# Issuing the stack copies of the first sequence from two queues, SyncE's and ScalarE's, instead of SyncE's alone

## The chip, the cores and the metric

The kernel runs on the eight cores of one Trainium2 chip. Each core works on its own four sequences; nothing is exchanged between cores. The metric is the device time of the slowest core in microseconds (us); lower is better. A core has five engines with an instruction stream each: TensorE (PE, with its weight loads as PEld), VectorE (DVE), ScalarE (ACT), GpSimd (POOL) and SyncE (SP), which here only issues transfers. Every stream runs in the order in which it was written, and the engines wait for one another through semaphores. Transfers (DMA) are issued by an engine's instruction stream and then run beside it.

## What is computed

One layer of a small language model: token embedding, attention, and a feed-forward part with a shift along the sequence. There are 32 sequences of 512 tokens, 256 channels, 16 heads of 16.

```python
h = tok(x)                          # three tables of width 256, 64, 16, each with its projection to 256
h = h + attn(layernorm(h))          # q, k, v with biases, rope on q and k, causal softmax, projection
h = h + ffn(layernorm(h))
# attn:
q, k, v = heads(wq, bq), heads(wk, bk), heads(wv, bv)
q, k = rope(q), rope(k)
att = softmax(where(causal, q @ k.T * scale, -inf))
y = (att @ v) @ wp.T + bp
# ffn, x1 is x shifted by one token:
xr, xk = mu_r * x + (1 - mu_r) * x1, mu_k * x + (1 - mu_k) * x1
out = sigmoid(xr @ W_r.T) * (relu(xk @ W_k.T) ** 2 @ W_v.T)
```

## The kernel before

A core handles its sequences 0 to 3 one behind the other, but the steps of neighbouring sequences are woven into each other. Each engine has a list of units in `ORDER`, written "step.key": "E2.1" is step E2 of sequence 1, and for attention units such as "M0.5" the key counts groups of four heads, four to a sequence, so M0.0 to M0.3 belong to sequence 0. The lists are fixed tables; an engine takes its units in exactly that order. Units of TensorE carry the PSUM slot that they write ("@A", "@B", "@C", "@L"); a slot is used again only when the unit that reads it out has done so (semaphore `emptied`).

The steps that matter here:

- gather and E: GpSimd gathers 128 table rows of 336 floats with an indirect DMA; TensorE transposes them (E0 to E3, line 478), and ScalarE copies the result from PSUM to embT (line 639).
- h0, h1: the embedding projections (line 489), copied out by ScalarE (line 647).
- s10, p10, n10 and s11, p11, n11: layer norm of the two token halves: statistics on VectorE, scale and shift on GpSimd, the normalised xn on ScalarE (line 731). x0, x1: xn transposed on TensorE (line 499), then split in a high and a low part by ScalarE (line 654) and VectorE (line 889).
- R0, I0, R1, I1: the two half-tiles of q and k for the heads of c = 0 and c = 1 (line 511); VectorE adds the bias and multiplies with cosine and sine (line 902), the add units join the two halves.
- hi0, hi1 on ScalarE (line 669): the rotated q and k are rounded to qk_hi. lo0, lo1: the rest goes to qk_lo (line 765).
- sh0, sl0, sh1, sl1 on SP (line 340): the copies from qk_hi and qk_lo into the two stacks qs and ks, from which the score matmuls read. A head's query and key are laid one above the other three times (hi with hi, hi with lo, lo with hi), so each c needs eight copies of qk_hi and four of qk_lo, 128 KB each, 16 partitions by 4 x 512 floats. The copies for j = 0 and j = 1 are the two halves of the rotation. Their landing counts up `hi_in[c]` and `lo_in[c]`.
- M0 to M5: scores for the row maxima on TensorE (line 426; the tiles with several head pairs begin at line 416), reduced on VectorE (lines 834 and 830). M0 waits for all twelve copies of its c. T: the maxima transposed (line 467), rounded by ScalarE (line 632) and copied by SP into the stacks (mh, ml, line 351).
- U: scores with the maxima subtracted (line 443), exponentiated by ScalarE (line 620); V: probabilities times values (line 457).
- wrest on ScalarE (line 739): four conversions of weights. "loadrest" on SP brings these weights; it waits for the fourth gather of sequence 0.

ScalarE's list around the place of the change reads, for sequence 0 and the start of sequence 1: hi0.0, E2.1, E3.1, wrest.0, h0.1, h1.1, E1.2, v1.0, E3.2, n10.1, E0.2, x0.1, E2.2, hi1.0, n11.1, h0.2, h1.2, x1.1, T.0. TensorE's reads: bias.0@A, R1.0@C, h1.1@A, E1.2@C, v1.0@L, E3.2@C, I1.0@B, E0.2@L, x0.1@A, E2.2@C, h0.2@L, M0.0@A, M1.0@B, h1.2@C, M2.0@A, M3.0@B, x1.1@C, M4.0@A, M5.0@B, v0.1@L, M0.1@B, T.0@C. Slot C is thus used by E2.1, then by R1.0, and later by h1.2, then by x1.1.

Of the kernel before, what the change touches and what calls it, by code (L numbers as in the profile page):

```python
# [21 lines left out]
TB = T // P  # L22
TH = T // 2
KC = C // P
HG = 4
# [69 lines left out]
    ),  # L95
    "act": (
# [13 lines left out]
    ),  # L110
    "dve": (
# [55 lines left out]
def tower(nc, ids, table, w_tok, w_qkv, b_qk, w_p, b_v, b_p, w_r, w_k, w_v, mu, cos_sin, consts, out):  # L167
    with ExitStack() as ctx:
# [126 lines left out]
        def bank(step, key, e=0):  # L295

            return ps[SLOT[step, key]][:, e, :]


        def sync_part(sp, item, key):  # L300
            b = G = key
# [17 lines left out]
                    sp.dma_start(ks[R64 * e + KQK:R64 * e + R64, :, :].bitcast(F32), neg.unsqueeze(1).to_broadcast([2, HP, T])).then_inc(neg_in, 16)  # L319
            elif item[:2] in ("sh", "sl"):  # L320

                c, part = int(item[2]), int(item[1] == "l")
                if b == 0:
                    sp.wait_ge(stack_set, 2)
                if part == 0:
                    sp.wait_ge(qk_hi_done, KC * b + c + 1)
                else:
                    sp.wait_ge(qk_lo_done, KC * b + c + 1)

                if b > 0:  # L330
                    last = NG * (b - 1) + 2 * c + 1
                    sp.wait_ge(filled, max(place(f"M{k}", last) for k in range(NM)))
                    sp.wait_ge(filled, max(place(f"U{k}", last) for k in range(NE)))
                src = (qk_hi, qk_lo)[part]
                for k in range(3):
                    for s, (stack, of) in enumerate(((qs, Q_PART[k]), (ks, K_PART[k]))):
                        if of != part:
                            continue
                        for j in range(2):
                            sp.dma_start(stack[2 * k + j:P:8, HG * c:HG * c + HG, :].bitcast(F32),  # L340
                                         src[R64 * s:R64 * s + R64, c, j, :].bitcast(F32)).then_inc((hi_in, lo_in)[part][c], 16)
# [53 lines left out]
            if (v := TURN[unit]) > 0:  # L395
                pe.wait_ge(emptied[SLOT[unit]], v)

        def tensor_part(pe, item, key, *_):
            b = G = key
            g = G % NG  # L400
            if item[0] == "M":
# [167 lines left out]
            elif item in ("k0", "k1"):  # L569
# [5 lines left out]
                for c in range(KC):  # L575
                    for m, (w, x, k) in enumerate(products):
                        mm = pe.matmul(bank(item, key)[:, TH * c:TH * c + TH], w[:, k, P * c:P * c + P], x[:, k, TH * u:TH * u + TH],
                                       start=(m == 0), stop=(m == len(products) - 1))
                mm.then_inc(filled, 1)
            elif item == "warm":  # L580


# [13 lines left out]
        @block.tensor
        def _(pe):
            pe.wait_ge(warm_set, 1)
            for unit in ORDER["pe"]:
                tensor_part(pe, *unit)  # L600


        def scalar_part(act, item, key):
# [60 lines left out]
            elif item[:2] == "hi":  # L664
                c = int(item[2])
                act.wait_ge(rope_sum, 2 * (KC * b + c + 1))
                if b > 0:
                    act.wait_ge(hi_in[c], 16 * 8 * b)
                act.activation(qk_hi[:, c], rot[0][:], ACT.Copy).then_inc(qk_hi_done, 1)  # L669
            elif item in ("Z0", "Z1"):  # L670
                c = int(item[1])
                act.wait_ge(filled, place(item, b))
# [46 lines left out]
                act.wait_ge(lo_done[n]["k"][u], turn(b) + 1)  # L719
                act.activation(mix_k[n][:, :, TH * u:TH * u + TH], mix_r[n][:, :, TH * u:TH * u + TH], ACT.Square).then_inc(sq_done[n][u], 1)  # L720
            elif item[0] == "n":

                j, u = int(item[1]) - 1, int(item[2])
                x, to = (h, xn) if j == 0 else (h1[own(b)], gate[own(b)])
                act.wait_ge(ln_shift[j], TB * b + 2 * u + 2)
                if b > 0 and j == 0:
                    act.wait_ge(filled, place(f"x{u}", b - 1))
                elif turn(b) > 0:
                    act.wait_ge(stored, 32 * b)
                for tb in (2 * u, 2 * u + 1):  # L730
                    act.activation(to[:, tb, :], x[:, tb, :], ACT.Identity, bias=ln[j]["shift"][:, tb:tb + 1],
                                   scale=ln[j]["rstd"][:, tb:tb + 1]).then_inc(ln_out[j][u], 1)
# [87 lines left out]
        def vector_part(dve, item, key):  # L820
# [257 lines left out]
```

## Time and profile before

| | us |
|---|---|
| median of 3 runs | 299.12 (298.47 to 299.37) |
| the profiled execution | 296.25 |
| its span, first to last instruction, slowest core (core 0) | 294.5 |
| spans of the eight cores | 290.5 to 294.5 |

| engine | busy us | share of the span |
|---|---|---|
| TensorE | 255.5 | 87% |
| VectorE | 211.2 | 72% |
| ScalarE | 173.5 | 59% |
| GpSimd | 167.4 | 57% |

The profile is that of core 0 in one execution. Times in it count from the core's first instruction. A busy share is a mean over the whole span; a stage can have another limit. Issuing a DMA is not counted as busy time of the engine that issues it. It stands in the timeline as a row of that engine's queue, "SPq" for SyncE. Neighbouring rows of one engine overlap a little, since an engine takes up the next instruction while the last one drains.

### The profile page before, as it was taken

To read this page: it belongs to the slowest core of one execution; us is meant where nothing else is said; L and a number is where in the kernel's file an instruction comes from. 1 tells how busy PE (TensorE), PEld (TensorE's weight loads), DVE (VectorE), ACT (ScalarE), POOL (GpSimd) and SP (SyncE) were. 2 spreads that over 40 slices of the span, in tenths; PEclk is the share of its full clock that TensorE was granted. 3 is DMA by queue.
4 is the path that set the end of the run, shared out by engine and by line. 5 is a ranking of instruction groups with operands and counts; after the bars stand their busy time and mean duration, and the time that the engine had idled before them with its cause. 6 is when DMAs were issued, how large, how long until landed. Compare 5 with 4: busy or idle time off the path is not lost.

```text
span 294.5 us, 5957 instructions; the slowest of 8 cores (290.5 to 294.5 us)
## 1 busy us (share of the span) xinstructions
PE 255.5 (87%) x2018; PEld 170.6 (58%) x2018; DVE 211.2 (72%) x531; ACT 173.5 (59%) x276; POOL 167.4 (57%) x211
## 2 busy tenths in 40 slices
PE   7077799898988989998899999998799998888884
PEld 3055578565444445466665686663547655557873
DVE  6026376899977866887788879977776977366774
ACT  1035356437385486466689765758736687875671
POOL 4624456955638627353787488276754884657310
PEclk9759999999999978999999999999669999999799
DMA  6987569731019325222411341251242121000013
GB/s 125 196 84 179 44 73 216 122 102 52 4 39 186 85 56 182 60 55 68 152 28 40 126 125 60 73 179 46 60 138 75 31 87 40 2 2 0 2 36 107
DMA packets 19571, 24.58 MB, mean 83 GB/s; under 512 B 6837, under 2 KB 10806, under 8 KB 19542
## 3 DMA queue, kind: packets, MB, share of 16 engines
q1 hardware_dynamic: 18774, 21.46, 25.9%
q0 software_dynamic: 768, 2.75, 9.5%
q8 instruction: 16, 0.26, 0.4%
q14 instruction: 13, 0.11, 0.1%
HBM read 7.42 MB, written 2.20 MB: 33 GB/s over the span
## 4 chain that ended last, share of the span: by engine, by line
PE 44%; DVE 14%; DMA 14%; ACT 9%; issue 6%; POOL 6%; SPq 5%; ACTq 0%; DVEq 0%; POOLq 0%
PE ps_pv L457 6%; SPq L340 5%; PE ps_L L566 4%; DMA emb<-in_table,row_id 4%; DMA qs<-qk_lo 4%; PE ps_L L511 4%; ACT probs L620 3%; DVE rot L902 3%; DMA inv_rows<-inv_dram 3%; DVE ps_B L834 2%; PE ps_A L489 2%; DMA inv_dram<-inv_sums 2%; PE ps_C L443 2%; PE ps_B L426 2%; POOL ln_rstd L1001 2%
## 5 line engine op out<-in xcount | busy, mean ns | idle before, releaser
L981 POOL TENSOR_SCALAR_AFFINE_SELECT probs<-probs 128x512 f32<-128x512 f32 x64 | 40.5, 647 | 44.6 <-ACT probs L620 44.5
L457 PE MATMUL ps_pv<-probs,vx 128*17 128x128 f32 (+3 forms) x512 | 46.0, 456 | 1.2 <-POOL probs L981 0.7
L620 ACT ACTIVATE probs<-ps_C 128x1024 f32<-128x1024 f32 (+2 forms) x35 | 29.3, 837 | 8.0 <-PE ps_C L443 7.8
L620 ACT ACTIVATE probs<-ps_B 128x1024 f32<-128x1024 f32 (+2 forms) x32 | 28.6, 893 | 8.3 <-PE ps_B L443 8.3
L620 ACT ACTIVATE probs<-ps_A 128x1024 f32<-128x1024 f32 (+2 forms) x29 | 26.4, 911 | 10.0 <-PE ps_A L443 9.9
L834 DVE CUSTOM_DVE_ANT_0 ps_A<-ps_A,cst 128x512 f32<-128x512 f32 (+1 forms) x46 | 28.1, 653 | 4.5 <-PE ps_A L426 4.5
L834 DVE CUSTOM_DVE_ANT_0 ps_C<-ps_C,cst 128x512 f32<-128x512 f32 (+1 forms) x44 | 26.9, 653 | 4.5 <-PE ps_C L426 4.4
L834 DVE CUSTOM_DVE_ANT_0 ps_B<-ps_B,cst 128x384 f32<-128x384 f32 (+1 forms) x38 | 22.9, 644 | 6.0 <-PE ps_B L426 5.9
L989 POOL DMA_INDIRECT emb<-in_table,row_id x16 | 16.0, 1001 | 17.1 <-PE ps_L L478 4.9
L457 PEld LDWEIGHTS ps_pv<-probs,vx 128*17 128x17 f32 x512 | 10.1, 96 | 17.3 <-issue 7.9
L805 POOL TENSOR_TENSOR mix_lo<-mix_k,mix_hi 128x512 fp32r<-128x512 f32 x9 | 11.6, 1290 | 11.9 <-ACT mix_hi L692 5.9
L443 PE MATMUL ps_C<-qs,ks 64*128 64x128 f32 (+3 forms) x90 | 15.9, 387 | 2.4 <-ACT probs L620 2.1
L834 DVE DVE_READ_ACCUMULATOR2_ANT rowmax<- 128x1 f32 x128 | 17.8, 139 | 0.0
L902 DVE SCALAR_TENSOR_TENSOR rot<-ps_L,bqk,rope 128x512 f32<-128x512 f32 x22 | 15.5, 744 | 3.2 <-PE ps_L L511 2.6
L765 POOL TENSOR_TENSOR qk_lo<-rot,qk_hi 128x1024 fp32r<-128x1024 f32 x6 | 14.2, 2372 | 4.5 <-ACT qk_hi L669 4.5
L627 ACT ACTIVATE y_raw<-ps_pv 128x512 f32<-128x512 f32 x16 | 9.5, 596 | 11.7 <-PE ps_pv L457 11.7
L426 PE MATMUL ps_B<-ks,qs 62*128 62x128 f32 (+3 forms) x94 | 15.0, 364 | 0.5 <-DMA qs<-qk_lo 0.5
L426 PE MATMUL ps_A<-ks,qs 62*128 62x512 f32 (+3 forms) x86 | 14.6, 372 | 0.9 <-DMA qs<-qk_lo 0.6
L443 PE MATMUL ps_A<-qs,ks 64*128 64x256 f32 (+3 forms) x82 | 13.1, 364 | 1.9 <-DVE rowmax L834 0.8
L443 PE MATMUL ps_B<-qs,ks 64*128 64x256 f32 (+3 forms) x84 | 14.0, 368 | 0.5 <-DVE rowmax L834 0.5
L426 PE MATMUL ps_C<-ks,qs 62*128 62x256 f32 (+3 forms) x76 | 13.9, 398 | 0.5 <-DVE rowmax L834 0.5
L443 PEld LDWEIGHTS ps_C<-qs,ks 64*128 64x128 f32 x90 | 8.5, 203 | 9.4 <-issue 4.2
(361 smaller groups left out, 693.0 us busy)
## 6 DMA issues: line engine op xcount, KB each, us to landing
qs<-qk_hi SPq DMA_DIRECT2D x32, 128.0 KB, 2.6
ks<-qk_hi SPq DMA_DIRECT2D x32, 128.0 KB, 2.6
ks<-qk_lo SPq DMA_DIRECT2D x16, 128.0 KB, 2.6
qs<-qk_lo SPq DMA_DIRECT2D x16, 128.0 KB, 2.6
y<-y_raw SPq DMA_DIRECT2D x48, 32.0 KB
inv_rows<-inv_dram SPq DMA_DIRECT2D x12, 128.0 KB
out_h<-gate SPq DMA_DIRECT2D x6, 256.0 KB, 2.2
probs<-in_w_qkv SPq DMA_DIRECT2D x1, 768.0 KB, 6.7
```

The lines of the kernel that those rows point to most:

```text
L340: sp.dma_start(stack[2 * k + j:P:8, HG * c:HG * c + HG, :].bitcast(F32), src[R64 * s:R64 * s + R64, c, j, :].bitcast(F32)).then_inc((hi_in ...
L426: mm = pe.matmul(tiles[e][:, j, :], qs[R64 * e:R64 * e + KQK, hp, P * tb:P * tb + P], ks[R64 * e:R64 * e + KQK, hp, 0:width], start=not se ...
L443: mm = pe.matmul(bank(item, key, e)[:, width * j:width * j + width], ks[rows, hp, P * sbk:P * sbk + P], qs[rows, hp, P * sbk:T], start=(j ...
L457: mm = pe.matmul(ps_pv[32 * hd:32 * hd + D + 1, P * sbk:T], vx[par][:, sbk, HG * g + hd, :], probs[sbk][:, hd % 2, hd // 2, :], start=(sbk ...
L511: mm = pe.matmul(bank(item, key), w[:, k, col:col + P], x[:, k, :], start=(m == 0), stop=(m == len(products) - 1))
L566: mm = pe.matmul(bank(item, key)[:, C * j:C * j + C], x[:, k, P * tb:P * tb + P], w[:, k, :], start=(m == 0), stop=(m == len(products) - 1))
L620: act.activation(to, src, ACT.Exp, scale=SCALE).then_inc(emptied[SLOT[item, key]], 1)
L765: engine.tensor_tensor(qk_lo[:, c], rot[0][:], qk_hi[:, c].bitcast(F32), ALU.subtract).then_inc(qk_lo_done, 1)
L834: dve.tensor_tensor_reduce(out=src, in0=src, in1=mask[:, T - width:T], scale=1.0, scalar=LOWEST, op0=ALU.add, op1=ALU.max, accum_out=rowma ...
L902: dve.scalar_tensor_tensor(out=rot[m][:, j, :], in0=bank(item, key), scalar=bqk[:, 2 * c + j:2 * c + j + 1], in1=rope[:, m, :], op0=ALU.ad ...
L981: pool.affine_select(out=diag, in_=diag, compare_op=ALU.is_ge, fill=0.0, base=0, pattern=[[0, HG], [1, P]], channel_multiplier=-1).then_in ...
L989: pool.indirect_dma_start(out=emb[:, tb, 0:EW], out_offset=None, in_=table, in_offset=bass.IndirectOffsetOnAxis(ap=row_id[:, TB * b + tb:T ...
```

## The change

The body of sh and sl becomes a function that takes the issuing engine and the halves j to copy. For sequence 0, SP issues j = 0 alone, and ScalarE issues j = 1 in four new units: th0.0 behind hi0.0, tl0.0 behind wrest.0, th1.0 behind hi1.0 and tl1.0 behind x1.1. For sequences 1 to 3 SP issues both halves as before. The lists of the other engines are unchanged; the text of ScalarE's list is set anew because its lines are broken at other places.

```diff
     "act": (
-        "E0.0 E1.0 wqkv.0 h0.0 E3.0 E2.0 n10.0 h1.0 x0.0 E1.1 n11.0 x1.0 v0.0 E0.1 hi0.0 E2.1 E3.1 wrest.0 h0.1 h1.1 "
-        "E1.2 v1.0 E3.2 n10.1 E0.2 x0.1 E2.2 hi1.0 n11.1 h0.2 h1.2 x1.1 T.0 v0.1 n10.2 U1.0 U2.0 U0.0 v1.1 U3.0 E1.3 "
+        "E0.0 E1.0 wqkv.0 h0.0 E3.0 E2.0 n10.0 h1.0 x0.0 E1.1 n11.0 x1.0 v0.0 E0.1 hi0.0 th0.0 E2.1 E3.1 wrest.0 tl0.0 "
+        "h0.1 h1.1 E1.2 v1.0 E3.2 n10.1 E0.2 x0.1 E2.2 hi1.0 th1.0 n11.1 h0.2 h1.2 x1.1 tl1.0 T.0 v0.1 n10.2 U1.0 U2.0 "
...
+        def stack_copies(engine, c, part, b, halves):
+            if b == 0:
+                engine.wait_ge(stack_set, 2)
+            engine.wait_ge((qk_hi_done, qk_lo_done)[part], KC * b + c + 1)
+
+            if b > 0:
+                last = NG * (b - 1) + 2 * c + 1
+                engine.wait_ge(filled, max(place(f"M{k}", last) for k in range(NM)))
+                engine.wait_ge(filled, max(place(f"U{k}", last) for k in range(NE)))
+            src = (qk_hi, qk_lo)[part]
+            for k in range(3):
+                for s, (stack, of) in enumerate(((qs, Q_PART[k]), (ks, K_PART[k]))):
+                    if of != part:
+                        continue
+                    for j in halves:
+                        engine.dma_start(stack[2 * k + j:P:8, HG * c:HG * c + HG, :].bitcast(F32),
+                                         src[R64 * s:R64 * s + R64, c, j, :].bitcast(F32)).then_inc((hi_in, lo_in)[part][c], 16)
...
             elif item[:2] in ("sh", "sl"):
...
+                stack_copies(sp, int(item[2]), int(item[1] == "l"), b, (0, 1) if b > 0 else (0,))
...
+            elif item[:2] in ("th", "tl"):
+                stack_copies(act, int(item[2]), int(item[1] == "l"), b, (1,))
```

The diff also brings code that no list calls: a TensorE unit "fill" of idle matmuls, and the layer-norm step n written as a function so that VectorE could run it too (ScalarE's n units go through this function, with the same instructions). The loads of loadrest and their wait for the gather are the same in both versions.

ScalarE's stream from hi0.0 (qk_hi) on, before; the embT rows are E2.1 and E3.1, the four conversions are wrest.0, and h<-ps_B is h0.1:

```order
L669 ACTIVATE qk_hi<-rot 128x1024
L639 ACTIVATE embT<-ps_C 128x384
L639 ACTIVATE embT<-ps_L 128x384
L739 ACTIVATE wp_hi<-probs 128x512
L739 ACTIVATE wr_hi<-probs 128x512
L739 ACTIVATE wk_hi<-probs 128x512
L739 ACTIVATE wv_hi<-probs 128x512
L647 ACTIVATE h<-ps_B 128x512
```

The same place on ScalarE in the changed kernel, from hi0.0 to the first copy of tl0.0:

```order
L692 ACTIVATE qk_hi<-rot 128x1024
L314 DMA qs<-qk_hi 16x4x512
L314 DMA ks<-qk_hi 16x4x512
L314 DMA qs<-qk_hi 16x4x512
L314 DMA ks<-qk_hi 16x4x512
L662 ACTIVATE embT<-ps_C 128x384
L662 ACTIVATE embT<-ps_L 128x384
L754 ACTIVATE wp_hi<-probs 128x512
L754 ACTIVATE wr_hi<-probs 128x512
L754 ACTIVATE wk_hi<-probs 128x512
L754 ACTIVATE wv_hi<-probs 128x512
L314 DMA ks<-qk_lo 16x4x512
```

Four issues (th0.0) now stand between hi0.0 and E2.1, and two (tl0.0) between wrest.0 and h0.1.

ScalarE's stream from hi1.0 on, before; then come n11.1, h0.2, h1.2, x1.1 and T.0:

```order
L669 ACTIVATE qk_hi<-rot 128x1024
L731 ACTIVATE xn<-h,ln_shift,ln_rstd 128x256 x2
L647 ACTIVATE h<-ps_L 128x512
L647 ACTIVATE h<-ps_C 128x512
L654 ACTIVATE x_hi<-ps_C 128x2x256
L632 ACTIVATE maxT<-ps_C 16x128
```

The same place on ScalarE in the changed kernel, to the first copy of tl1.0:

```order
L692 ACTIVATE qk_hi<-rot 128x1024
L314 DMA qs<-qk_hi 16x4x512
L314 DMA ks<-qk_hi 16x4x512
L314 DMA qs<-qk_hi 16x4x512
L314 DMA ks<-qk_hi 16x4x512
L620 ACTIVATE xn<-h,ln_shift,ln_rstd 128x256 x2
L670 ACTIVATE h<-ps_L 128x512
L670 ACTIVATE h<-ps_C 128x512
L677 ACTIVATE x_hi<-ps_C 128x2x256
L314 DMA ks<-qk_lo 16x4x512
```

Four issues (th1.0) stand between hi1.0 and n11.1, and two (tl1.0) between x1.1 and T.0. On SP each of the rows `L340 DMA ... x2` of sequence 0 becomes one without the x2, at the same place.

## Rows read from the trace of the kernel before

**Rows 1.** The page, part 4: the chain that ended last, shares by line.

```profile
PE ps_pv L457 6%; SPq L340 5%; PE ps_L L566 4%; DMA emb<-in_table,row_id 4%; DMA qs<-qk_lo 4%; PE ps_L L511 4%; ACT probs L620 3%; DVE rot L902 3%; DMA inv_rows<-inv_dram 3%; DVE ps_B L834 2%; PE ps_A L489 2%; DMA inv_dram<-inv_sums 2%; PE ps_C L443 2%; PE ps_B L426 2%; POOL ln_rstd L1001 2%
```

**Rows 2.** Timeline, SP's queue: start us, us, what; first and last copies for c = 0.

```profile
40.36 1.30 SPq L340 DMA_DIRECT2D qs<-qk_hi  x2
...
47.01 1.23 SPq L340 DMA_DIRECT2D qs<-qk_lo  x2
```

**Rows 3.** Timeline, TensorE: bias.0, R1.0, E3.2, E0.2, x0.1, h0.2, M0.0, M0.2.

```profile
40.45 0.69 PE L594 MATMUL ps_A<-probs,ones_row 1*128 1x256 f32 x2
41.07 0.74 PE L511 MATMUL ps_C<-x_hi,wqkv_hi 128*128 128x512 f32 x2
...
46.88 0.49 PE L478 MATMUL ps_C<-cst,emb 128*128 128x128 f32 x3
...
48.60 0.49 PE L478 MATMUL ps_L<-cst,emb 128*128 128x128 f32 x3
49.67 0.63 PE L499 MATMUL ps_A<-cst,xn 128*128 128x128 f32 x4 [0.57 <-ACT xn L731]
...
50.46 2.76 PE L489 MATMUL ps_L<-wtok,embT 128*128 128x256 f32 x12
53.83 0.50 PE L426 MATMUL ps_A<-ks,qs 62*128 62x512 f32 x2 [0.61 <-DMA qs<-qk_lo]
...
74.00 0.50 PE L426 MATMUL ps_A<-ks,qs 62*128 62x512 f32 x2
```

**Rows 4.** Timeline, issues of other transfers: on SP's queue, then on GpSimd.

```profile
24.41 0.36 SPq L313 DMA_DIRECT2D muc<-in_mu  x1
...
50.78 0.95 POOL L989 DMA_INDIRECT emb<-in_table,row_id  x1 [0.30 <-issue]
```

**Rows 5.** Timeline, ScalarE: hi0.0, E2.1, the end of wrest.0, h0.1, n10.1.

```profile
39.21 1.06 ACT L669 ACTIVATE qk_hi<-rot 128x1024 fp32r<-128x1024 f32 x1 [5.87 <-DVE rot L759]
40.17 0.47 ACT L639 ACTIVATE embT<-ps_C 128x384 f32<-128x384 f32 x1
40.55 0.48 ACT L639 ACTIVATE embT<-ps_L 128x384 f32<-128x384 f32 x1
...
42.48 0.63 ACT L739 ACTIVATE wv_hi<-probs 128x512 fp32r<-128x512 f32 x1
44.67 0.60 ACT L647 ACTIVATE h<-ps_B 128x512 f32<-128x512 f32 x1 [1.56 <-issue]
...
48.43 1.09 ACT L731 ACTIVATE xn<-h,ln_shift,ln_rstd 128x256 f32<-128x256 f32 x2 [0.37 <-POOL ln_shift L1004]
```

**Rows 6.** Timeline, ScalarE: hi1.0, n11.1, h0.2, h1.2.

```profile
54.23 1.06 ACT L669 ACTIVATE qk_hi<-rot 128x1024 fp32r<-128x1024 f32 x1 [2.92 <-DVE rot L759]
55.41 1.09 ACT L731 ACTIVATE xn<-h,ln_shift,ln_rstd 128x256 f32<-128x256 f32 x2
56.41 0.58 ACT L647 ACTIVATE h<-ps_L 128x512 f32<-128x512 f32 x1
57.39 0.60 ACT L647 ACTIVATE h<-ps_C 128x512 f32<-128x512 f32 x1 [0.40 <-PE ps_C L489]
```

**Rows 7.** Timeline, TensorE: x1.1, first rows of M4.0 and M5.0, T.0.

```profile
58.04 0.66 PE L499 MATMUL ps_C<-cst,xn 128*128 128x128 f32 x4
58.96 0.28 PE L416 MATMUL ps_A<-mbf 64*128 64x256 bf16 x2 [0.27 <-DVE rowmax L834]
...
60.00 0.28 PE L416 MATMUL ps_B<-mbf 64*128 64x256 bf16 x2 [0.40 <-DVE rowmax L834]
...
62.44 0.22 PE L467 MATMUL ps_C<-cst,rowmax 64*16 64x64 f32 x2
```

**Rows 8.** Timeline, VectorE: the reduction of M4.0.

```profile
59.80 1.22 DVE L830 TENSOR_REDUCE rowmax<-ps_A 128x4 f32<-128x1024 f32 x1
```

**Rows 9.** Windows: stretch, its length, busy us by engine (instructions), granted clock, DMA share, GB/s.

```profile
63.00:86.00 23.00, 21.32 (x167) 12.16 (x165) 20.67 (x54) 14.39 (x22) 11.11 (x17) 1.00 0.10 31
86.00:100.00 14.00, 11.37 (x97) 6.35 (x97) 10.65 (x26) 8.77 (x12) 9.91 (x11) 1.00 0.73 148
```

**Rows 10.** Windows near the end of the span, same columns.

```profile
270.35:273.60 3.25, 0.63 (x4) 0.42 (x4) 1.40 (x3) 3.25 (x8) 1.21 (x3) 0.98 0.00 0
273.60:276.50 2.90, 2.76 (x13) 2.79 (x14) 2.52 (x6) 1.63 (x3) 1.73 (x2) 0.50 0.02 6
```

More of the change, by code:

```diff
@@ L152, in count_results @@
     for u in ORDER["pe"]:
-        if len(u) == 3:
+        if len(u) == 3 and u[2] in SLOTS:
             unit = u[:2]
@@ L320, in sync_part @@
             elif item[:2] in ("sh", "sl"):
[L322 to L341, printed above, removed]
+                stack_copies(sp, int(item[2]), int(item[1] == "l"), b, (0, 1) if b > 0 else (0,))
             elif item in ("mh", "ml"):
@@ L396, in slot_free, with tensor_part @@
                 pe.wait_ge(emptied[SLOT[unit]], v)
-        def tensor_part(pe, item, key, *_):
+        def tensor_part(pe, item, key, how=""):
             b = G = key
@@ L579, in tensor_part @@
                 mm.then_inc(filled, 1)
+            elif item[:4] == "fill":
+                if key > 0:
+                    pe.wait_ge(y_out, key)
+                for _ in range(int(how)):
+                    pe.matmul(ps_pv[:].rearrange("p (k t) -> p k t", t=P), warm[:], warm[:].unsqueeze(1).to_broadcast([P, TB, P]),
+                              start=True, stop=True, skip_group_check=True)
             elif item == "warm":
@@ L600, in _, with normalise @@
                 tensor_part(pe, *unit)
+        def normalise(engine, item, b):
+            j, u = int(item[1]) - 1, int(item[2])
+            x, to = (h, xn) if j == 0 else (h1[own(b)], gate[own(b)])
+            engine.wait_ge(ln_shift[j], TB * b + 2 * u + 2)
+            if b > 0 and j == 0:
+                engine.wait_ge(filled, place(f"x{u}", b - 1))
+            elif turn(b) > 0:
+                engine.wait_ge(stored, 32 * b)
+            for tb in (2 * u, 2 * u + 1):
+                shift, rstd = (ln[j][name][:, tb:tb + 1] for name in ("shift", "rstd"))
+                if engine is nc.scalar:
+                    step = engine.activation(to[:, tb, :], x[:, tb, :], ACT.Identity, bias=shift, scale=rstd)
+                else:
+                    step = engine.tensor_scalar(to[:, tb, :], x[:, tb, :], rstd, shift, ALU.mult, ALU.add)
+                step.then_inc(ln_out[j][u], 1)
         def scalar_part(act, item, key):
@@ L721, in scalar_part @@
             elif item[0] == "n":
[L723 to L732, printed above, removed]
+                normalise(act, item, key)
             elif item == "wqkv":
@@ L879, in vector_part @@
                 dve.tensor_scalar(mu_less[:], muc[:], -1.0, None, ALU.add).then_inc(mu_set, 1)
+            elif item[0] == "n" and item[1] in "12":
+                normalise(dve, item, b)
             elif item[0] == "s" and item[1] in "12":
```

22 rows, old and new, of the table ORDER are left out of this document.

## The prediction, made before the changed kernel ran

> **What bounds the kernel now.** The chain of work that ended last comes first: by line, SP's copy issues (SPq L340) hold 5% of the span and the landing of qs<-qk_lo another 4% [rows 1]. That is what the change cuts at, so the next view is the stretch in which sequence 0 is copied, 39 to 63 us of the trace, engine by engine. On SP's queue the twelve copies of the first half of the stacks go out one behind the other, the first at 40.36 and the last ending at 48.24 (47.01 + 1.23): 7.88 us, 0.66 us each [rows 2]. The reader should then ask who waits for them. TensorE does, once: M0.0 starts at 53.83 after an idle time of 0.61 us that the landing ended [rows 3]. Until 53.22 (50.46 + 2.76) TensorE was at work on steps that its order puts ahead of M0.0, nearly without a gap: it has one idle piece of 0.57 us before x0.1, which ScalarE ended [rows 3]. So copies that land earlier, by whatever amount, bring M0.0 forward by 0.61 us at most. The second half of the stacks (c = 1) is read first by M0.2, which runs at 74.00 with no idle time ahead of it [rows 3]. **The gain is at most 0.61 us.**
>
> **What the change moves.** Of 24 copies of sequence 0, twelve go from SP to ScalarE: th0.0 four, tl0.0 two, th1.0 four, tl1.0 two. The bytes, the sources and the counts that M0.0 waits for stay. Nothing changes for sequences 1 to 3. The loads that wait for the gathers are the same in both kernels, and the new branches "fill" and normalise on DVE are called by no entry of the order: both at nothing, since no instruction is added on any other engine.
>
> The price lies on ScalarE. The trace of before has no DMA issue on ScalarE, so I bound it by the nearest rows: 0.36 us (SP's issue of mu, the shortest) below, 0.95 us (a gather's issue on GpSimd) above [rows 4]; and less than 0.36 if ScalarE went on while it issues, which is the first rival. I take 0.66 us, since these are the same transfers with the same shape, issued by the same kind of instruction [rows 2]. Then four cost 2.63 us and two 1.31.
>
> The Trainium skill, "Advanced Engine Details and Errata", section "Sequencer Loop", speaks for the rival: while a control instruction runs in microcode, other engine instructions can be read and queued. By it ScalarE's work would go on beside the issues and the sum would be that of rival A. No row of before can show which holds on ScalarE.
>
> *Step 1, th0.0.* It stands right behind hi0.0 and waits for that step's own result, as SP's copies did: SP began at 40.36, hi0.0 ended at 40.27 [rows 2, 5]. Behind it on ScalarE are E2.1, E3.1, the four conversions of wrest.0, then h0.1. E2.1 ran at 40.17; now it can start at 40.36 + 2.63 = 42.99 and ends at 43.47 [rows 5]. Who waits for E2.1: it empties slot C, and the next user of C is R1.0 on TensorE. R1.0 began at 41.07, straight behind bias.0 [rows 3]. Now it begins at about 43.5: **+2.4 us, on TensorE itself**, an idle piece that did not exist.
>
> *Step 2, to x0.1.* From R1.0 to the end of E0.2 at 49.09 TensorE has no gap, so that end moves to 51.5 [rows 3]. x0.1 also needs n10.1, which ScalarE does behind E3.2: E3.2's matmuls end at 47.37 + 2.4 = 49.8, its eviction takes 0.48 and n10.1 1.09, so 51.4 [rows 3, 5]. x0.1 begins at 51.5 where it began at 49.67: the old idle 0.57 is used up, **+1.9**. tl0.0 (1.31) stands ahead of h0.1, which waited 1.56 us for others [rows 5]; 2.8 (E2.1's delay) + 1.31 - 1.56 is 2.6, within 0.2 of what TensorE loses anyway, so I cost it at nothing. If that cover were gone, it would cost up to 1.3.
>
> *Step 3, M0.0.* TensorE is free for it at 53.22 + 1.9 = 55.1. The copies had landed by 53.83 with one queue [rows 3]; with two the last is issued by 47.3 (SP ends its six at 44.4, ScalarE's last two come behind wrest.0, which ended at 43.11 and now ends 2.8 us later) where it ended at 48.24, so they are no later, and the wait for them is gone, and with it the gain: **+1.3** against 53.83. What is late is no longer the copies.
>
> *Step 4, th1.0.* hi1.0 ended at 55.29 [rows 6]; what it waits for on VectorE (I1.0, then x0.1, then the sums of the rotation) hangs on x0.1, so it ends at 57.2. Four issues then run to 59.9. Behind them: n11.1 (1.00), h0.2 (0.58), h1.2 (0.60) [rows 6], so slot C is empty at 62.05 and x1.1 on TensorE, which needs n11.1 and that slot, begins there instead of 58.04 [rows 7]: **+4.0**. In the meantime VectorE finishes M0.0 to M3.0, so the two idle pieces of 0.27 and 0.40 us behind x1.1 [rows 7] fall away: +3.35. From VectorE's side: M4.0's matmuls end 1.3 us after x1.1 begins, at 63.4, where its reduction began at 59.80 [rows 8]: +3.6. tl1.0 goes out by 64.6, while T.0 on TensorE, at 62.44 before [rows 7], comes not before 65.8, so it is hidden.
>
> *Step 5, what follows.* From 63 to 86 us VectorE is busy 20.67 of 23 us and TensorE 21.32 [rows 9]. All of it hangs on M4.0, M5.0 and T.0, so the whole machine starts later together, and there is no load or gather that could be overtaken. I carry **+3.4 us** to the end. The profiled execution is 296.25 us with a span of 294.5; it would become 299.65 and 297.9. The median of the runs before, 299.12, is 2.87 above that execution, and the delay is the same in both, so I forecast 299.12 + 3.4 = **302.5 us**.
>
> As a formula with the price d of one issue: each of the steps 1 and 4 puts 4d on the path, and 0.2, 0.55, 0.45 and 0.65 us of old slack are used up, so the delay is 8d - 1.85. With d = 0.36 it is 1.0 us (300.1), with 0.95 it is 5.75 (304.9). It is nothing at d = 0.23.
>
> **Rivals.** *A, not slower:* ScalarE's issues do not hold back its activations (d below 0.23 us on its instruction stream). Place: E2.1 behind th0.0. Then only the landing counts: 299.12 - 0.61 = 298.5 us. For it: nothing in the trace shows that ScalarE stops. Against it: SP's rows show each issue filling 0.66 us of its queue before the next. Chance 0.14.
>
> *B, the delay is given back:* it arises as worked out, but the idle time of TensorE later takes it up: 1.68 us from 63 to 86 and 2.63 us from 86 to 100 [rows 9]. If the larger of these absorbs it, 302.5 - 2.6 = 299.9. Against it: these are waits for VectorE, ScalarE and the next copies, which are all just as late. Chance 0.10.
>
> *C, the clock falls too:* the new idle pieces of TensorE are about 2.4 us each. Near the end of before, with 0.63 us of work in 3.25, the granted clock went to the 1.2 GHz level, and the next 2.9 us ran at 0.50 of full speed [rows 10]: about 1.4 us lost. The same once here gives 303.9. Against it: the stretches ahead of these idle pieces are full, and the other idle pieces of 0.6 us in this part left the clock whole. Chance 0.08.
>
> **How the numbers follow.** Forecast 0.68, A 0.14, B 0.10, C 0.08. What two measurements of this kernel can tell apart is about 0.3%, 0.9 us. A is a gain of 0.2%, so most of it counts as no change (0.10) and a part as faster (0.04, and 0.01 for what I did not think of). B divides into 0.06 no change and 0.04 slower; forecast and C are slower but for 0.01. So faster 0.05, no change 0.17, slower 0.78. The range goes from rival B's 299.8 to the upper bound of the issue price, 304.9, which holds C as well.
>
> **What would show it.** In the trace after: ACTq issues of 0.6 to 0.7 us between hi0.0 and E2.1; R1.0 at 43.5 with an idle piece of over 2 us that ScalarE's embT eviction ends; x0.1 at 51.5; M0.0 at 55.1 with no wait for a DMA; ACTq issues again behind hi1.0 and x1.1 at about 62, with an idle piece of over 2 us before it. The forecast is wrong if E2.1 still begins within 1 us of hi0.0's end, or if x1.1 is late as said but sequence 1's first maxima are not.

## The result, and the profile after

| | before | after |
|---|---|---|
| median, us | 298.8 (297.34 to 299.37, 4 runs) | 305.71 (304.49 to 306.47, 4 runs) |
| profiled execution, us | 296.25 | 304.49 |
| its span, slowest core, us | 294.5 | 302.7 |

The ratio is 1.0262, with a 95% interval of 1.0214 to 1.031. Some executions of any of these kernels are longer because the cores of one die of the chip run at a lower clock; the ratios leave such executions out, so they are not always the quotient of the two medians. The kernel became slower, by more than the forecast of 302.5 us and beyond the end of the range, 304.9.

The page of the changed kernel is that of its slowest core, core 5: the span, and the chain that ended last, by line.

```profile
span 302.7 us, 5961 instructions; the slowest of 8 cores (298.0 to 302.7 us)
PE ps_pv L456 8%; PE ps_L L565 5%; PE ps_L L510 5%; DMA emb<-in_table,row_id 5%; DVE rot L919 3%; ACT probs L643 3%; PE ps_L L523 2%; PE ps_C L425 2%; PE ps_A L488 2%; PE ps_C L442 2%; PE ps_A L442 2%; PE ps_B L442 2%; PE ps_B L425 2%; PE ps_A L425 2%; ACTq L314 2%
```

SP's copy issues (5%) and the landing of qs<-qk_lo (4%), which led the chain before [rows 1], are no longer among its costliest lines. In their place stands ScalarE's own issue time, ACTq L314, with 2%. The chain no longer runs through SP's copies, and the kernel is slower all the same.

Where it went is best seen on core 0, since hi0.0 starts there at 39.22 us, against 39.21 before. ScalarE's timeline after (start us, us, what; ACTq is an issue on ScalarE's stream; in brackets idle time and what ended it):

```profile
39.22 1.06 ACT L692 ACTIVATE qk_hi<-rot 128x1024 fp32r<-128x1024 f32 x1 [5.86 <-DVE rot L774]
40.36 0.62 ACTq L314 DMA_DIRECT2D qs<-qk_hi  x1
41.02 0.61 ACTq L314 DMA_DIRECT2D ks<-qk_hi  x1
41.66 0.62 ACTq L314 DMA_DIRECT2D qs<-qk_hi  x1
42.30 0.89 ACTq L314 DMA_DIRECT2D ks<-qk_hi  x1
43.29 0.49 ACT L662 ACTIVATE embT<-ps_C 128x384 f32<-128x384 f32 x1 [3.01 <-issue]
43.57 0.97 ACTq L314 DMA_DIRECT2D ks<-qk_lo  x1
...
46.13 0.59 ACT L670 ACTIVATE h<-ps_B 128x512 f32<-128x512 f32 x1
...
58.08 1.06 ACT L692 ACTIVATE qk_hi<-rot 128x1024 fp32r<-128x1024 f32 x1 [2.80 <-DVE rot L774]
59.22 0.54 ACTq L314 DMA_DIRECT2D qs<-qk_hi  x1
...
61.33 0.63 ACTq L314 DMA_DIRECT2D ks<-qk_hi  x1
62.06 1.09 ACT L620 ACTIVATE xn<-h,ln_shift,ln_rstd 128x256 f32<-128x256 f32 x2 [2.93 <-PE ps_B L425]
63.53 0.58 ACT L670 ACTIVATE h<-ps_C 128x512 f32<-128x512 f32 x1
```

E2.1 followed hi0.0 directly before, at 40.17 [rows 5]. Now it starts at 43.29, 0.10 us after the end of the last issue of th0.0 (42.30 + 0.89). n11.1 likewise starts 0.10 us after the last issue of th1.0 (61.33 + 0.63). The two issues of tl0.0 behave otherwise: the first goes out at 43.57, while E2.1 is still at work, although E3.1 and the four conversions stand ahead of it in the list. TensorE on the same core, the rows that answer to [rows 3, 7]: R1.0, h1.1, x0.1, M0.0, x1.1, the first row of M4.0, and T.0.

```profile
43.83 0.74 PE L510 MATMUL ps_C<-x_hi,wqkv_hi 128*128 128x512 f32 x2 [2.68 <-ACT embT L662]
...
45.52 4.23 PE L488 MATMUL ps_A<-wtok,embT 128*128 128x256 f32 x12
...
53.63 0.63 PE L498 MATMUL ps_A<-cst,xn 128*128 128x128 f32 x4
...
57.11 0.51 PE L425 MATMUL ps_A<-ks,qs 62*128 62x512 f32 x2
...
64.17 0.66 PE L498 MATMUL ps_C<-cst,xn 128*128 128x128 f32 x4 [2.98 <-ACT h L670]
64.76 0.28 PE L415 MATMUL ps_A<-mbf 64*128 64x256 bf16 x2
...
69.14 0.22 PE L466 MATMUL ps_C<-cst,rowmax 64*16 64x64 f32 x2
```

Both idle pieces are where the prediction put them: 2.68 us before R1.0 and 2.98 before x1.1, each ended by ScalarE emptying slot C. M0.0 no longer waits for a transfer. But h1.1's twelve matmuls took 4.23 us; twelve of the same shape took 2.76 before [rows 3]. The windows of core 0 say why (stretch, length, busy us by engine with instructions, granted clock, DMA share, GB/s):

```profile
41.00:45.00 4.00, 1.32 (x6) 0.98 (x6) 0.94 (x3) 1.71 (x4) 2.51 (x2) 1.00 0.70 124
45.00:48.50 3.50, 3.50 (x10) 2.75 (x9) 2.74 (x3) 1.72 (x4) 1.30 (x1) 0.51 1.08 219
62.00:66.00 4.00, 1.83 (x21) 1.48 (x22) 1.80 (x7) 2.65 (x5) 3.54 (x3) 0.95 0.81 172
66.00:68.00 2.00, 2.00 (x10) 2.00 (x11) 2.00 (x4) 0.00 (x0) 0.00 (x0) 0.50 0.40 128
```

Behind each idle piece TensorE on core 0 works without a gap at 0.50 or 0.51 of full speed, the 1.2 GHz level. From hi0.0 to T.1 no core ran at that level in the execution before. In the one after, every core does, for 6.8 to 13.7 us; five of the eight fall behind the first idle piece and all eight behind the second.

The table gives means over the eight cores, in us, worked out from the starts in each core's timeline of the profiled execution; T.0 is taken at ScalarE's rounding of it. It includes the experiments of the next section.

| | hi0.0 to R1.0 | R1.0 to hi1.0 | hi0.0 to M0.0 | hi1.0 to x1.1 | x1.1 to T.0 | hi0.0 to T.0 | T.0 to end |
|---|---|---|---|---|---|---|---|
| before | 1.8 | 13.1 | 14.8 | 4.0 | 4.6 | 23.6 | 229.5 |
| after | 4.9 | 14.2 | 17.9 | 6.2 | 5.9 | 31.2 | 229.4 |
| e1, TensorE kept busy | 4.9 | 13.2 | 17.2 | 6.4 | 4.0 | 28.4 | 229.1 |
| e4, activations for issues | 4.5 | 13.8 | 17.2 | 6.0 | 6.1 | 30.4 | 228.8 |
| e7, e4 with TensorE kept busy | 4.5 | 13.2 | 16.7 | 6.1 | 3.9 | 27.7 | 229.0 |
| e2b, first heads alone | 4.8 | 14.5 | 18.0 | 3.4 | 4.2 | 26.9 | 229.8 |
| e3, second heads alone | 1.8 | 13.2 | 14.4 | 6.3 | 5.6 | 26.8 | 228.9 |
| e5, issues later | 1.9 | 13.2 | 15.0 | 4.4 | 4.6 | 24.0 | 228.9 |
| e6, before, later gap filled | 1.9 | 13.3 | 15.3 | 5.2 | 4.6 | 24.9 | 227.6 |

Up to T.0 the changed kernel loses 31.2 - 23.6 = 7.6 us on the mean core; from there to the end it needs the same time as before. So, in these executions, the whole loss arises before T.0.

### The profile page after: what moved, and what is told of

It is laid out like the page before. It is cut to its first block, busy times and chain, and to the rows that moved or that the text cites. A ratio compares the mean times of both kernels' runs of the same rounds, so it can differ in the third digit from the quotient of the medians.

```text
span 302.7 us, 5961 instructions; the slowest of 8 cores (298.0 to 302.7 us)
## 1 busy us (share of the span) xinstructions
PE 262.9 (87%) x2018; PEld 176.0 (58%) x2018; DVE 211.6 (70%) x531; ACT 173.7 (57%) x276; POOL 167.1 (55%) x211
## 4 chain that ended last, share of the span: by engine, by line
PE 55%; DVE 12%; ACT 10%; DMA 8%; POOL 7%; issue 6%; ACTq 2%; POOLq 0%; DVEq 0%
PE ps_pv L456 8%; PE ps_L L565 5%; PE ps_L L510 5%; DMA emb<-in_table,row_id 5%; DVE rot L919 3%; ACT probs L643 3%; PE ps_L L523 2%; PE ps_C L425 2%; PE ps_A L488 2%; PE ps_C L442 2%; PE ps_A L442 2%; PE ps_B L442 2%; PE ps_B L425 2%; PE ps_A L425 2%; ACTq L314 2%
## 5 line engine op out<-in xcount | busy, mean ns | idle before, releaser
L849 DVE CUSTOM_DVE_ANT_0 ps_C<-ps_C,cst 128x512 f32<-128x512 f32 (+1 forms) x44 | 26.9, 653 | 4.5 <-PE ps_C L425 4.4
L780 POOL TENSOR_TENSOR qk_lo<-rot,qk_hi 128x1024 fp32r<-128x1024 f32 x6 | 14.2, 2368 | 4.6 <-ACT qk_hi L692 4.6
L425 PE MATMUL ps_B<-ks,qs 62*128 62x128 f32 (+3 forms) x94 | 15.3, 373 | 0.3 <-DVE rowmax L849 0.3
L442 PE MATMUL ps_A<-qs,ks 64*128 64x256 f32 (+3 forms) x82 | 13.1, 365 | 2.0 <-DVE maxT L857 0.8
L692 ACT ACTIVATE qk_hi<-rot 128x1024 fp32r<-128x1024 f32 x8 | 8.4, 1056 | 10.8 <-DVE rot L774 10.8
```

The costliest lines, as they stand in the source:

```text
L425: mm = pe.matmul(tiles[e][:, j, :], qs[R64 * e:R64 * e + KQK, hp, P * tb:P * tb + P], ks[R64 * e:R64 * e + KQK, hp, 0:width], start=not se ...
L442: mm = pe.matmul(bank(item, key, e)[:, width * j:width * j + width], ks[rows, hp, P * sbk:P * sbk + P], qs[rows, hp, P * sbk:T], start=(j ...
L780: engine.tensor_tensor(qk_lo[:, c], rot[0][:], qk_hi[:, c].bitcast(F32), ALU.subtract).then_inc(qk_lo_done, 1)
L849: dve.tensor_tensor_reduce(out=src, in0=src, in1=mask[:, T - width:T], scale=1.0, scalar=LOWEST, op0=ALU.add, op1=ALU.max, accum_out=rowma ...
```

## Experiments

The theory: ScalarE is held by the issues (the prediction's term), and the clock falls behind the two idle pieces of TensorE that this leaves (rival C, at a higher price). The rivals: the second queue of transfers itself does harm, or the loss is held time alone. Ratios are to the kernel before on the same chip, whose median was 297.61 us on the chip of e1 to e4 and 296.57 us on that of e2b and e5 to e7. The expected times of e1 to e4 start from 298.8 us, so they are best read as ratios to that; read so, e1 (1.0111) and e4 (1.020) came out within what the theory gave, and e3 just under it (1.0069, where 301 us would have been 1.0074).

**e1_fill_both: does the clock take a part?** In the changed kernel, idle matmuls, whose result nobody reads, run in the two places where TensorE waits.

```diff
-  E3.1@L bias.0@A R1.0@C h1.1@A
+  E3.1@L bias.0@A fill.0@12 R1.0@C h1.1@A
-  M2.0@A M3.0@B x1.1@C
+  M2.0@A M3.0@B fill.0@14 x1.1@C
```

> The changed kernel with idle matmuls on TensorE (into the PV bank, which nothing uses yet) where TensorE waits for ScalarE: 12 ahead of R1.0 and 14 ahead of x1.1. Theory A (the loss is ScalarE held for 3 us at two places, plus stretches at the 1.2 GHz level that follow the two idle pieces): the granted clock stays 1.00 from 42 to 75 us on all cores, T.0 comes 2 to 3.5 us earlier, the time falls from 305.7 to 302 to 304. Theory B (the loss is the issues alone, which are dearer than thought): the clock may stay up but the time stays at 305 to 306.5. Theory C (the copies of two queues get in each other's way): no change either.

Ratio 1.0111 (1.0028 to 1.0194), 300.5 us against 297.61. TensorE on core 0: the fillings, and R1.0 and x1.1 behind them.

```profile
40.13 2.76 PE L584 MATMUL ps_pv<-warm 128*128 128x512 bf16 x12
42.75 0.73 PE L510 MATMUL ps_C<-x_hi,wqkv_hi 128*128 128x512 f32 x2
...
51.51 0.63 PE L498 MATMUL ps_A<-cst,xn 128*128 128x128 f32 x4 [0.73 <-ACT xn L620]
...
58.98 3.19 PE L584 MATMUL ps_pv<-warm 128*128 128x512 bf16 x14
62.57 0.66 PE L498 MATMUL ps_C<-cst,xn 128*128 128x128 f32 x4 [0.39 <-ACT h L670]
```

The fillings sit where TensorE would have waited anyway; hi0.0 to R1.0 is 4.9 us with them and without them. The clock stays at 1.00 from hi0.0 to T.1 on all eight cores, and hi0.0 to T.0 shrinks from 31.2 to 28.4 us. So of the 7.6 us, 31.2 - 28.4 = **2.8 us are the clock**, and 28.4 - 23.6 = **4.8 us are time in which ScalarE was held**. This split is that of the mean core in one execution of each kernel. By the times of the slowest core the clock's part is 1.5% (1.0262 - 1.0111), some 4.5 us, and by e4 and e7 below 0.75% (1.020 - 1.0125), some 2.2 us; the intervals are too wide to choose between them.

**e4_busy_scalar: is it the transfers, or only the time on ScalarE?** The kernel before, with all copies on SP. In the places of th0.0 and th1.0 ScalarE does three activations of 128 x 1024 into memory that is not yet in use, and issues nothing; this is added work that leaves the output as it was. The code below leaves out the new unit's semaphore waits.

```diff
-  hi0.0 E2.1 E3.1 wrest.0 ...  hi1.0 n11.1
+  hi0.0 d0.0 E2.1 E3.1 wrest.0 ...  hi1.0 d1.0 n11.1
+  if item[0] == "d":
+      ...
+      for spare in (mix_r[0][:], mix_k[0][:], x2T[0][:, :, 1:T + 1]):
+          act.activation(spare, rope[:], ACT.Copy)
```

> The kernel before, all copies on SP, but ScalarE does three activations of 128x1024 into memory not yet in use (some 3 us) at the places of th0.0 and th1.0, each time after waiting for hi0.0 or hi1.0 as these do. Theory A: the same loss as the change, 304 to 307, with the same idle pieces and the same stretches at 1.2 GHz. Theory B: the same loss too. Theory C (a second queue beside SP's): no loss from it, only what ScalarE's time costs on the path as predicted, 301 to 303.

Ratio 1.020 (1.0126 to 1.0274), 303.49 us against 297.61. TensorE on core 0, R1.0 and x1.1:

```profile
42.78 0.72 PE L512 MATMUL ps_C<-x_hi,wqkv_hi 128*128 128x512 f32 x2 [2.53 <-ACT embT L647]
...
61.99 1.12 PE L500 MATMUL ps_C<-cst,xn 128*128 128x128 f32 x4 [2.90 <-ACT h L655]
```

With not one transfer moved, the same two idle pieces appear, every core falls to 1.2 GHz for 6.8 to 10.3 us, and hi0.0 to T.0 becomes 30.4 us.

**e7_busy_scalar_filled: e4 with TensorE kept busy.** The two fillings of e1 in e4.

```diff
-  E3.1@L bias.0@A R1.0@C ...  M2.0@A M3.0@B x1.1@C
+  E3.1@L bias.0@A fill.0.12 R1.0@C ...  M2.0@A M3.0@B fill.0.14 x1.1@C
   # ScalarE as in e4: hi0.0 d0.0 E2.1 ... hi1.0 d1.0 n11.1
```

> All copies on SP, ScalarE busy with three activations of 128x1024 at the places of th0.0 and th1.0, and idle matmuls on TensorE ahead of R1.0 and x1.1 (12 and 14). Theory A: the clock stays at 1.00 from 40 to 75 us and the loss is that of the changed kernel with the same idle matmuls, ratio 1.008 to 1.014: ScalarE's held time alone, with no copy on a second queue. If the copies on ScalarE's queue cost anything beyond that, this one is nearer to 1.00.

Ratio 1.0125 (1.0066 to 1.0184), 300.5 us against 296.57, beside 1.0111 for e1. Without a single transfer on ScalarE the loss is again about 30.4 - 27.7 = 2.7 us of clock and 27.7 - 23.6 = 4.1 us of held time. In e4 and e7 ScalarE was held a little less (4.5 us up to R1.0 against 4.9, and 6.0 to 6.1 from hi1.0 to x1.1 against 6.2 to 6.4), which is most of the difference to 4.8. So no harm of the second queue itself is seen beside the held time.

**e2_first_heads_only, e2b_first_heads_only and e3_second_heads_only: one part alone.** e2 keeps th0.0 and tl0.0 and gives the copies of the second half of the heads back to SP; e3 keeps th1.0 and tl1.0 alone. e2 took 300.41, 311.26, 317.6 and 299.99 us, which gives no interval, so the same kernel was measured again as e2b.

```diff
   # e2, e2b
-  hi1.0 th1.0 n11.1 h0.2 h1.2 x1.1 tl1.0 T.0
+  hi1.0 n11.1 h0.2 h1.2 x1.1 T.0
-  stack_copies(sp, ..., b, (0, 1) if b > 0 else (0,))
+  stack_copies(sp, ..., b, (0, 1) if b > 0 or item[2] == "1" else (0,))
   # e3
-  hi0.0 th0.0 E2.1 E3.1 wrest.0 tl0.0 h0.1
+  hi0.0 E2.1 E3.1 wrest.0 h0.1
-  stack_copies(sp, ..., b, (0, 1) if b > 0 else (0,))
+  stack_copies(sp, ..., b, (0, 1) if b > 0 or item[2] == "0" else (0,))
```

> Of the change only th0.0 and tl0.0 (the copies of c = 0); those of c = 1 are issued by SP as before. Theory A: R1.0 late by 2.5 to 3 us and a stretch at 1.2 GHz behind it on some cores; no second idle piece at x1.1; time 300.5 to 302.5 against 298.8. Theory B: about half of the loss, 302. Theory C: the copies of c = 0 are the ones whose landing TensorE waits for, so nearly the whole loss is here, 304 to 306.

> Of the change only th0.0 and tl0.0, once more, timed. Theory A, with what the profile of this kernel showed (T.0 later by 3.3 us, a stretch at 1.2 GHz behind R1.0 on all cores but one): ratio 1.007 to 1.014.

> Of the change only th1.0 and tl1.0 (the copies of c = 1); those of c = 0 are issued by SP as before. Theory A: x1.1 late by 2 to 2.5 us, a stretch at 1.2 GHz behind it on most cores; time 301 to 303.5 against 298.8. Theory B: about half of the loss, 302. Theory C: no loss, 298.5 to 299.5, since nobody waits for these copies before M0.2.

e2b: 1.0093 (1.0056 to 1.013), 299.57 us against 296.57. e3: 1.0069 (1.0032 to 1.0107), 299.53 us against 297.61. R1.0 in e2b and x1.1 in e3, both on core 0:

```profile
43.02 0.73 PE L510 MATMUL ps_C<-x_hi,wqkv_hi 128*128 128x512 f32 x2 [2.75 <-ACT embT L662]
```

```profile
60.86 1.11 PE L498 MATMUL ps_C<-cst,xn 128*128 128x128 f32 x4 [3.24 <-ACT h L670]
```

Each part makes its own idle piece, and on seven of eight cores in each kernel the clock falls for some microseconds. Up to T.0 they lose 26.9 - 23.6 = 3.3 and 26.8 - 23.6 = 3.2 us, together 6.5 where both parts lose 7.6. The difference is in the columns from hi1.0 to T.0: in e2b a part of the first delay is made up there (3.4 against 4.0 us, and 4.2 against 4.6), and th1.0 closes that way.

**e5_later_issue: the same twelve issues at other places.** ScalarE issues as many copies as in the changed kernel, but behind work that it has been handed already.

```diff
-  hi0.0 th0.0 E2.1 E3.1 wrest.0 tl0.0 h0.1 h1.1 E1.2 v1.0
+  hi0.0 E2.1 E3.1 wrest.0 th0.0 h0.1 h1.1 E1.2 tl0.0 v1.0
-  hi1.0 th1.0 n11.1 h0.2 h1.2 x1.1 tl1.0 T.0 v0.1 n10.2
+  hi1.0 n11.1 h0.2 h1.2 x1.1 th1.0 T.0 v0.1 tl1.0 n10.2
```

> The same twelve issues on ScalarE as in the change, at other places of its list: th0.0 behind wrest.0 and tl0.0 behind E1.2 (so that E2.1 and E3.1 are not held), th1.0 behind x1.1 and tl1.0 behind v0.1 (so that n11.1, h0.2 and h1.2 are not held). Theory A (it is what stands behind the issues that costs): R1.0 at its old place, about 1.8 us behind hi0.0, no idle piece of 2 us, the clock 1.00 from 40 to 75 us; h0.1 late by 1.3 us, which is passed on in part: 0 to +2 us, ratio 1.00 to 1.007. Theory B (issues on ScalarE are dear wherever they stand): about as slow as the change, ratio 1.02.

Ratio 1.0005 (0.9972 to 1.0037), 296.55 us against 296.57: no change. ScalarE on core 0:

```profile
40.37 1.06 ACT L692 ACTIVATE qk_hi<-rot 128x1024 fp32r<-128x1024 f32 x1 [7.43 <-DVE rot L774]
41.33 0.47 ACT L662 ACTIVATE embT<-ps_C 128x384 f32<-128x384 f32 x1
41.51 0.62 ACTq L314 DMA_DIRECT2D qs<-qk_hi  x1
41.70 0.48 ACT L662 ACTIVATE embT<-ps_L 128x384 f32<-128x384 f32 x1
42.07 0.63 ACT L754 ACTIVATE wp_hi<-probs 128x512 fp32r<-128x512 f32 x1
42.16 0.61 ACTq L314 DMA_DIRECT2D ks<-qk_hi  x1
```

The issues of th0.0 run beside E3.1 and wrest.0, which stand ahead of them in the list. E2.1 keeps its place straight behind hi0.0, and R1.0 is where it was before (1.9 against 1.8 us). What stands behind the issues is held here too, but has time to spare: v1.0, behind tl0.0, starts at 48.53 us, 0.05 us after the last issue ended (47.42 + 1.06) and 0.3 us later behind hi0.0 than before, and n10.1 is back at its place (9.20 us behind hi0.0, against 9.22). The price of an issue is not a property of the issue alone: here nothing of it reaches the end.

e5 also tests the gain by itself, since it has two queues and no loss. hi0.0 to M0.0 is 15.0 us, against 14.8 before. The last of the twelve issues ended 8.0 us behind hi0.0's start on the mean core, against 9.5 before, and M0.0 came no earlier for it. On core 4 TensorE still waits for the landing:

```profile
53.60 0.50 PE L425 MATMUL ps_A<-ks,qs 62*128 62x512 f32 x2 [1.49 <-DMA qs<-qk_lo]
```

The windows while the copies run, e5 on core 4 and then before on core 0 (columns as above):

```profile
44.00:46.00 2.00, 2.00 (x19) 1.94 (x17) 1.77 (x8) 1.15 (x3) 1.58 (x3) 1.00 1.10 236
46.00:48.00 2.00, 2.00 (x12) 1.46 (x10) 0.43 (x3) 1.66 (x4) 1.19 (x3) 1.00 1.08 225
48.00:50.00 2.00, 1.46 (x12) 1.40 (x11) 1.28 (x3) 1.56 (x4) 1.39 (x2) 1.00 0.99 219
```

```profile
46.00:48.00 2.00, 2.00 (x17) 1.87 (x16) 1.18 (x7) 1.25 (x3) 1.73 (x4) 1.00 1.09 212
48.00:50.00 2.00, 1.43 (x10) 1.04 (x9) 1.20 (x2) 1.53 (x4) 1.01 (x3) 1.00 1.08 222
```

The DMA engines are as full with two issuing streams as with one, and move about the same (219 to 236 and 212 to 222 GB/s). So in this place it was not the issuing stream that set when the copies landed, and the gain that the prediction allowed, 0.61 us, did not come out. On core 2 of e5 the wait for the landing was 1.86 us, and the clock fell behind it; on the other seven cores it stayed up, as the expectation had it for all eight.

**e6_before_filled: can the kernel before be made faster in this way?** On all eight cores of before, the clock falls between 105 and 111 us, at the change from one sequence to the next. e6 is the kernel before, with five idle matmuls in two places there.

```diff
-  U0.3@C M5.4@B U1.3@C T.4@A
+  U0.3@C fill.3@2 M5.4@B U1.3@C fill.3@3 T.4@A
```

> All copies on SP as before, and idle matmuls on TensorE where it waits for VectorE ahead of the stretch at 1.2 GHz that begins at 106 us in the kernel before: two ahead of M5.4 and three ahead of T.4. If idle pieces of 0.5 to 0.7 us are what lets the clock fall there, that stretch goes or becomes shorter and the kernel is 1 to 3 us faster than before (ratio 0.990 to 0.997). If they are not, the stretch stays or comes a little later, ratio 0.998 to 1.003.

Ratio 1.0014 (0.998 to 1.0049), 297.22 us against 296.57: a miss. Windows of the same stretch, first e6 on core 7, then before on core 0:

```profile
103.00:116.00 13.00, 11.79 (x99) 5.03 (x99) 9.90 (x27) 8.20 (x13) 6.75 (x8) 1.00 0.20 54
```

```profile
103.00:116.00 13.00, 11.54 (x72) 5.83 (x76) 8.02 (x22) 9.20 (x13) 6.46 (x7) 0.74 0.35 107
```

The stretch runs at full clock now; of the eight cores one still falls at 114 us and another at 133. From T.0 to the end the mean core needs 227.6 us instead of 229.5. T.0 to T.5 takes 56.7 us instead of 57.9, but T.0 to T.8 98.0 instead of 98.5, so part of it is given back at once. The time does not show the rest. In this execution the slowest core, core 7, had lost it before the edit's place was reached, at M0.0:

```profile
56.63 0.80 PE L425 MATMUL ps_A<-ks,qs 62*128 62x512 f32 x2 [2.94 <-DMA qs<-qk_lo]
```

Three of the eight cores waited 1.9 to 2.9 us for the landing there, and on all three the clock fell at about 56 us. How much of the edit's gain such waits hide on other executions stays open; the interval allows a gain of 0.2% at most. No version faster than the kernel before was found.

## Why the prediction was right in direction and too small

*What bounds the gain: the sign right, the bound read from too little.* M0.0 has no wait for a transfer after, as said, since TensorE comes to it later. The bound of 0.61 us was one core's wait in one execution; on core 2 of the same execution it was 1.48 us, and in e6, which copies as before, it is 2.94 us on one core, so more could have been won. The shares of 5% and 4% that the reading began with are only about half sequence 0's: the chain before runs through SP's copies and their landing from 40.36 to 53.69 us, and again from 86.24 to 99.19 us for sequence 1, which the change leaves to SP. e5 shows that the second queue wins none of it: M0.0 still waits, and the time is the same. The Trainium skill, "DMA: Bandwidth & Descriptors", section "Issuing engines are not separate DMA queues", has it that transfers of all issuers share the same 16 engines, and that a second issuer saves only issuing time. The windows of e5 agree, with a DMA share of 0.99 to 1.10 from two issuers.

*Rival A, ScalarE not held: no at this place.* E2.1 started 0.10 us after the last issue, as n11.1 did. e4 shows that time on ScalarE alone makes nearly the same loss up to T.0 (6.8 of 7.6 us), and e7 the same again with the clock held. But the condition that the prediction named, a price under 0.23 us for each issue on ScalarE's stream, was met in e5, where the issues ran beside work that stands ahead of them, though each took some 0.6 us. The Trainium skill, "Advanced Engine Details and Errata", section "Sequencer Loop", has it that other engine instructions can be read and queued while a control instruction is carried out. What stands ahead of an issue does go on beside it (e5); what stands behind four of them started only after the last (E2.1, n11.1), and there the rows decide.

*Steps 1 to 5,* with the delay in us against before, means over the cores from the table. The clock held is e1 minus before; with the clock is after minus before.

| at | predicted | measured, clock held | measured, with the clock |
|---|---|---|---|
| R1.0 (step 1) | +2.4 | +3.1 | +3.0 |
| hi1.0 (step 2) | +1.9 | +3.1 | +4.1 |
| M0.0 (step 3) | +1.3 | +2.4 | +3.2 |
| x1.1 (step 4) | +4.0 | +5.4 | +6.3 |
| T.0 (steps 4, 5) | +3.4 | +4.8 | +7.6 |
| end (step 5) | +3.4 | +4.4 | +7.5 |

- **Rival C is the step that failed most.** It had a chance of 0.08 and one fall at 1.4 us. The fall came behind both idle pieces and cost 1.0 us up to hi1.0 and 1.8 us more up to T.0, 2.8 us in all (e1 against after; e7 against e4 gives 2.7), where the sum had put nothing. The argument against it, "the stretches ahead of these idle pieces are full", was no protection: on core 0 TensorE was busy for 5.00 us of the 5 from 36 to 41 and again from 56 to 61, and the clock fell nevertheless. The one row of before that the prediction had with an idle piece of this length [rows 10] showed a fall, and that row should have carried the chance.
- **Step 2: the old idle time of 0.57 us was not used up.** With the clock held, R1.0 to hi1.0 is 13.2 us where it was 13.1, and e1 still has 0.73 us idle before x0.1. The prediction followed n10.1 over ScalarE and TensorE only, although its own row of n10.1 shows a wait of 0.37 us that GpSimd's ln_shift ended [rows 5]. In e1 on core 0 that wait is still there:

```profile
50.27 1.09 ACT L620 ACTIVATE xn<-h,ln_shift,ln_rstd 128x256 f32<-128x256 f32 x2 [0.53 <-POOL ln_shift L1021]
```

  ln_shift in turn needs the statistics s10.1 from VectorE, and in VectorE's list these stand behind R1.0's two rotations. VectorE on core 0, after and then before: the rotations, wv_lo, s10.1.

```profile
45.76 1.41 DVE L919 SCALAR_TENSOR_TENSOR rot<-ps_C,bqk,rope 128x512 f32<-128x512 f32 x2 [3.81 <-PE ps_C L510]
47.08 1.56 DVE L889 SCALAR_TENSOR_TENSOR wv_lo<-probs,wv_hi 128x512 fp32r<-128x512 f32 x1
48.57 0.74 DVE L830 BATCH_NORM_STATS2 ln_stats<-h 128x6 f32<-128x256 f32 x2
```

```profile
42.76 1.41 DVE L902 SCALAR_TENSOR_TENSOR rot<-ps_C,bqk,rope 128x512 f32<-128x512 f32 x2 [0.82 <-PE ps_C L511]
44.09 1.05 DVE L874 SCALAR_TENSOR_TENSOR wv_lo<-probs,wv_hi 128x512 fp32r<-128x512 f32 x1
45.30 0.75 DVE L815 BATCH_NORM_STATS2 ln_stats<-h 128x6 f32<-128x256 f32 x2 [0.16 <-ACT h L647]
```

  s10.1 moved from 45.30 to 48.57, as R1.0 did from 41.07 to 43.83, so the wait for xn moved with R1.0 as a whole. This is some 0.5 us of the miss.
- **The price of an issue** was taken at 0.66 us; on core 0 the four of th0.0 took 0.62, 0.61, 0.62 and 0.89, with gaps and a hand-over of 0.10 on top. R1.0 is 3.1 us late on the mean core; with the 0.2 us of slack that the prediction allowed there, this is 0.82 for each issue, inside the bounds of 0.36 to 0.95. That is 0.7 us of the miss. tl0.0 cost nothing, as said, but not by the cover that was worked out: its issues ran beside E2.1, E3.1 and wrest.0, and h0.1 followed wrest.0 at once, at 46.13.
- **Step 3's gain was right, its time was not:** no wait for the landing, but the delay of steps 1 and 2 came through whole (3.1 us, less the wait that is gone, 0.8 us on the mean core before).
- **Step 4 was nearly right.** th1.0 added 5.4 - 3.1 = 2.3 us where 2.1 was worked out, and 4.6 - 4.0 = 0.6 of it fell away behind x1.1 (the two idle pieces, 0.27 and 0.40); M4.0 follows x1.1 at once after.
- **Step 5 was right, and rival B wrong.** T.0 to the end is 229.5 before and 229.4 after: nothing to speak of is given back. Two sums of the prediction are off by 0.1 us, without effect: 51.5 - 49.67 is 1.83 and not 1.9, and rival B's 299.9 stands as 299.8 in the range.

So 4.8 of held time against 3.4 forecast, and 2.8 of clock against none: 7.6 us.

## What to carry to other kernels

The price of a transfer's issue on a compute engine is read from the list of that engine: where it ran beside work that stands ahead of it, and what stands behind it had time to spare, it was free; directly behind the instruction whose result it copies it held everything after it, here 3 us for four copies. Where a forecast leaves new idle pieces on TensorE, the trace's own idle pieces of like length are the rows that say what the clock may do behind them; here the fall added more than half as much again (2.8 us) as the wait itself (4.8). And before a second issuing stream is added, look at whether the DMA engines are full while the copies run, since here, where they were full, the copies landed no earlier.

## What was not expected of the hardware

- Idle pieces of TensorE of 2.5 to 3.2 us (4.3 on core 4) were followed by the 1.2 GHz level on every core of the changed kernel, although TensorE had worked on core 0 without a gap ahead of them. It was not behind each: three cores (2, 3 and 6) kept 1.00 behind the first piece, of 2.5 to 2.8 us, and fell behind the second. Some 3 us of idle matmuls in their place (e1, e7) kept it at 1.00 on all eight cores.
- One issue on ScalarE can take far longer than its neighbours. On core 4 of the changed kernel the third copy of th0.0 took 2.27 us, and E2.1 was held for 4.66 us; the reason was not found.

```profile
41.46 2.27 ACTq L314 DMA_DIRECT2D qs<-qk_hi  x1
...
44.74 0.49 ACT L662 ACTIVATE embT<-ps_C 128x384 f32<-128x384 f32 x1 [4.66 <-issue]
```
- The wait of M0.0 for the last copy is not a fixed size: 0.61 us on core 0 of the kernel before, up to 2.94 in e6 with the same copies, and behind the three longest of these the clock fell as well, as behind the 1.86 us on core 2 of e5.
